# A down projection whose weight groups are stored with the moving operand as one row, loaded tile by tile, and with its waits reordered

## The diff under test

- The down buffers are stored as (tile c, column tile j, column x) in place of (j, c, x). The 512 columns that one matmul streams then lie in one row of 2 KB; before they were four rows of 512 bytes at a stride of 1,536 bytes.
- A group is loaded by one transfer per tile c, each of 512-byte rows, in place of one transfer of 1,536-byte rows (1,024 in groups of two tiles). The semaphore counts follow.
- The loads of y are issued behind those of groups 3 and 4 (in the last chunk also behind groups 19 and 20). In chunk 0 the second load of sums and the load of chunk 1's a11 follow group 3, and the rest weights follow group 10.
- In the last chunk, token tile 4 closes with groups 17, 19, 20, 18 and waits for each group as it comes to it; before it waited for all four ahead of the first.
- ScalarE and VectorE split group 18 ahead of the epilogue of tile 11, do the last chunk's remaining epilogues in the order of the token tiles, and order the casts, splits and row norms at the end of chunk 0 and the start of chunk 1 anew.

```diff
-        split_pair(down, "down0", [P, HID_TILES, DG, P])
+        split_pair(down, "down0", [P, DG, HID_TILES, P])
...
     def d_count(chunk, n):
-        return sum(d_buf(c, i) == d_buf(chunk, n) for c in range(chunk + 1) for i in range(len(D_TILES))
-                   if c < chunk or i <= n)
+        return sum(D_TILES[i][1] - D_TILES[i][0] for c in range(chunk + 1) for i in range(len(D_TILES))
+                   if d_buf(c, i) == d_buf(chunk, n) and (c < chunk or i <= n))
...
-            blocks = w_d.rearrange("(a j h) p c x -> a h p j c x", a=2, h=2)[hid_half, h, :, :, c:c + high - low, :]
-            sp.dma_start(d_rows(down_raw[b], n), blocks.rearrange("p j c x -> p j (c x)")).then_inc(d_in[b], 16)
+            blocks = w_d.rearrange("(a j h) p c x -> a h c p j x", a=2, h=2)
+            for i in range(high - low):
+                sp.dma_start(down_raw[b][:, i, :, :], blocks[hid_half, h, c + i]).then_inc(d_in[b], 16)
...
                 load_sums(0)
-                load_sums(1)
-                load_x_op(chunk + 1, "a11")
-                load_rest()
...
-            sp.wait_ge(act_spread, ACT_SPREADS * (chunk + 1))
-            sp.wait_ge(pool_spread, POOL_SPREADS * (chunk + 1))
-            for half in range(2):
-                row = chunk * FCH + half * FCH // 2
-                sp.dma_start(y[half], x1_dram[row:row + FCH // 2, :].rearrange("(t p) c -> p t c", p=P)
-                             ).then_inc(y_in, 16)
-            if last:
-                load_d(chunk, 19)
-                load_d(chunk, 20)
             for n in range(3, 19 if last else 21):
                 load_d(chunk, n)
+                if n == 3 and not last:
+                    load_sums(1)
+                    load_x_op(chunk + 1, "a11")
+                elif n == 4:
+                    if last:
+                        load_d(chunk, 19)
+                        load_d(chunk, 20)
+                    sp.wait_ge(act_spread, ACT_SPREADS * (chunk + 1))
+                    sp.wait_ge(pool_spread, POOL_SPREADS * (chunk + 1))
+                    for half in range(2):
+                        row = chunk * FCH + half * FCH // 2
+                        sp.dma_start(y[half], x1_dram[row:row + FCH // 2, :].rearrange("(t p) c -> p t c", p=P)
+                                     ).then_inc(y_in, 16)
+                elif n == 10 and not last:
+                    load_rest()
...
     def vector(dve):
...
             split_d(chunk, 17)
             if not last:
                 split_x(chunk + 1, "s3", range(HK))
+            split_d(chunk, 18)
             finish_tile(chunk, 11)
-            if last:
+            if not last:
+                split_d(chunk, 19)
+                invert(chunk, 0, HK)
+                split_x(chunk + 1, "s2", range(HK))
+                split_d(chunk, 20)
+                split_x(chunk + 1, "a22", range(HK))
+                split_rest(chunk + 1)
+                split_x(chunk + 1, "s1", range(HK))
+                finish_tile(chunk, 12)
+            else:
                 invert(chunk, 2, 3)
                 scale_row(2)
-            split_d(chunk, 18)
-            if not last:
-                invert(chunk, 0, HK)
-                split_x(chunk + 1, "s2", range(HK))
-                split_d(chunk, 19)
-                split_d(chunk, 20)
-                split_rest(chunk + 1)
-                split_x(chunk + 1, "a22", range(HK))
-                finish_tile(chunk, 12)
-                split_x(chunk + 1, "s1", range(HK))
-                finish_tile(chunk, 13)
-            else:
                 invert(chunk, 3, 4)
-                finish_tile(chunk, 12)
-                for t in range(HK, FT - 1):
-                    finish_tile(chunk, FT + t + 1)
+                for t in range(HK, FT):
+                    finish_tile(chunk, FT + t)
                     invert(chunk, t, t + 1)
...
     def tensor(pe):
...
-                last = nc.tensor.matmul(down_ps[t].rearrange("p (j x) -> p j x", x=P), inner[:, half, c, rows],
-                                        part[b][:, :, c - low, :], start=opens and i == 0,
-                                        stop=closes and i == len(parts) - 1)
+                last = nc.tensor.matmul(down_ps[t], inner[:, half, c, rows],
+                                        part[b][:, c - low, :, :].rearrange("p j x -> p (j x)"),
+                                        start=opens and i == 0, stop=closes and i == len(parts) - 1)
...
-        def close_tile(chunk, groups, t):
+        def close_tile(chunk, groups, t, waits=False):
             for n in groups:
+                if waits:
+                    pe.wait_ge(d_ready, d_split_count(chunk, n))
                 last = down(chunk, n, t, False, n == groups[-1])
...
-                closing = PASSES[2][2][-4:]
-                for n in closing:
-                    pe.wait_ge(d_ready, d_split_count(chunk, n))
+                closing = (17, 19, 20, 18)
                 for t in range(HK, FT):
-                    close_tile(chunk, closing, t)
+                    close_tile(chunk, closing, t, waits=t == HK)
```

More of the change, by code:

```diff
@@ L224, in memory @@
     with ExitStack() as down:
-        split_pair(down, "down0", [P, HID_TILES, DG, P])
+        split_pair(down, "down0", [P, DG, HID_TILES, P])
         sb(down, "between_down", [P, 10, P])
-        split_pair(down, "down1", [P, HID_TILES, DG, P])
-        split_pair(down, "down2", [P, HID_TILES, DG, P])
+        split_pair(down, "down1", [P, DG, HID_TILES, P])
+        split_pair(down, "down2", [P, DG, HID_TILES, P])
     sb(ctx, "pair_raw0", [P, 2, KT, P])
@@ L262, in memory @@
     with ExitStack() as last_down:
-        split_pair(last_down, "down3", [P, HID_TILES, DG, P])
+        split_pair(last_down, "down3", [P, DG, HID_TILES, P])
         sb(last_down, "under_down4", [P, 8, P])
-        split_pair(last_down, "down4", [P, HID_TILES, DG, P])
+        split_pair(last_down, "down4", [P, DG, HID_TILES, P])
     split_pair(ctx, "a11", [P, HK, HT])
@@ L1184, in d_released, with d_rows @@
         return d_used, chunk * len(D_RELEASES) + D_RELEASES.index(n) + 1
-    def d_part(buf, n):
+    def d_rows(buf, n):
         low, high = D_TILES[n]
-        return buf[:, :, 0:high - low, :]
-    def d_rows(buf, n):
-        return d_part(buf, n).rearrange("p j c x -> p j (c x)")
+        return buf[:, 0:high - low, :, :].rearrange("p c j x -> p (c j x)")
     def root_ranges(chunk):
@@ L1727, in scalar @@
                 copy_rest(chunk)
+                cast_w(chunk, first(0), "t3")
             rest_silu(chunk)
-            cast_w(chunk, first(0), "t3")
+            if chunk == 0:
+                cast_w(chunk, first(0), "t3")
             rest_up(chunk)
@@ L1820, in scalar @@
                 cast_x(chunk + 1, "s3", range(HK))
+            split_d(chunk, 18)
             drain(chunk, 11)
-            if last:
+            if not last:
+                cast_x(chunk + 1, "s2", range(HK))
+                split_d(chunk, 19)
+                take_roots(chunk, 0, HK)
+                split_d(chunk, 20)
+                cast_x(chunk + 1, "a22", range(HK))
+                cast_rest(chunk + 1)
+                norm_row(chunk, 0)
+                norm_row(chunk, 1)
+                cast_x(chunk + 1, "s1", range(HK))
+                drain(chunk, 12)
+                norm_row(chunk, 2)
+                norm_row(chunk, 3)
+                drain(chunk, 13)
+            else:
                 take_roots(chunk, 2, 3)
                 norm_row(chunk, 1)
-            split_d(chunk, 18)
-            if not last:
-                take_roots(chunk, 0, HK)
-                cast_x(chunk + 1, "s2", range(HK))
-                split_d(chunk, 19)
-                split_d(chunk, 20)
[L1831 to L1837, removed]
-            else:
                 take_roots(chunk, 3, 4)
                 norm_row(chunk, 3)
-                drain(chunk, 12)
-                for t in range(HK, FT - 1):
-                    drain(chunk, FT + t + 1)
+                for t in range(HK, FT):
+                    drain(chunk, FT + t)
                     take_roots(chunk, t, t + 1)
[L1845 to L1848, removed]
+                    if t == FT - 1:
+                        norm_row(chunk, t, slice(HT, HID))
+                    elif t % 2:
+                        norm_row(chunk, t)
     def vector(dve):
@@ L1937, in split_d @@
                 rest = slice(REST, 2 * REST)
-                low(down_lo[b][:, :, 0, :], down_raw[b][:, :, 0, :], down_hi[b][:, :, 0, :])
-                low(down_hi[b][rest, :, 1, :], down_raw[b][rest, :, 1, :], down_hi[b][rest, :, 1, :]
+                low(down_lo[b][:, 0, :, :], down_raw[b][:, 0, :, :], down_hi[b][:, 0, :, :])
+                low(down_hi[b][rest, 1, :, :], down_raw[b][rest, 1, :, :], down_hi[b][rest, 1, :, :]
                     ).then_inc(d_ready, 1)
@@ L2118, in vector @@
             if chunk > 0:
-                finish_tile(chunk - 1, 14)
```

(52 more changed lines are left out.)

## The computation

```python
x = L0_attn_x                                          # (2, 1024, 1024) f32
x = layernorm(x + attn(x, Wq, bq, Wk, bk, Wv, bv, Wo, bo))
xf = x / 128.0
gate = einsum('bsh,ih->bsi', xf, w_gate)               # w_gate, w_up: (2752, 1024)
up = einsum('bsh,ih->bsi', xf, w_up)
inter = trunc(clip(silu(gate) * up * 128, -128, 127)).astype(int8)
down = einsum('bsi,hi->bsh', inter, w_down)            # w_down: (1024, 2752)
x = layernorm(x + trunc(clip(down * 128, -128, 127)).astype(int8))
```

## Where the time went without the edit

| what | before |
|---|---|
| median of 3 runs (lowest to highest) | 1999.36 us (1996.41 to 2001.71) |
| profiled execution: its time, its span | 2000.65 us, 1998.8 us |
| mean granted clock of TensorE | 0.995 |
| TensorE matmuls, busy | 1948.5 us, 97% |
| VectorE, ScalarE busy | 1374.1 us (69%), 997.3 us (50%) |
| down projection, high parts (L2311) | x704, mean 399 ns, 13.6 us idle before them, until VectorE's low part (L1853) |
| down projection, low parts (L2311) | x672, mean 398 ns |
| loads of down weights (L1344) | 34 of 768 KB, 8 of 512 KB |

### Profiler output for the unedited kernel

One profiled execution on the slowest core, in us unless ns is written; L12 is line 12 of the kernel. 1 busy time (PEld: TensorE's weight loads), 2 busy tenths in 40 slices (PEclk: granted clock), 3 DMA queues, 4 the chain that ended last, 5 costly groups with the idle time before them and its releaser, 6 DMA issues.

```text
span 1998.8 us, 28598 instructions
## 1 busy us (share of the span) xinstructions
PE 1948.5 (97%) x10248; PEld 1583.3 (79%) x10248; DVE 1374.1 (69%) x1846; ACT 997.3 (50%) x1326; POOL 166.8 (8%) x92
## 2 busy tenths in 40 slices
PE   8999999999999999999999999999999999999996
PEld 6878888888877777788888887787778888887785
DVE  3234676576579967987777776388977777775386
ACT  4335666566567842644444444246564444444233
POOL 0001111112113312000000002000000000002000
PEclk9999999999999999999999999999999999999998
DMA  6458457657676468311111116737131111105233
GB/s 202 145 176 273 127 177 235 191 197 215 178 238 216 167 189 274 116 52 64 53 52 63 42 42 193 237 107 268 43 105 42 63 47 58 63 21 189 74 103 114
DMA packets 227568, 270.47 MB, mean 135 GB/s; under 512 B 106800, under 2 KB 185776, under 8 KB 223536
## 3 DMA queue, kind: packets, MB, share of 16 engines
q1 hardware_dynamic: 227504, 269.63, 41.9%
HBM read 206.68 MB, written 62.91 MB: 135 GB/s over the span
## 4 chain that ended last, share of the span: by engine, by line
PE 80%; DVE 7%; DMA 4%; SPq 3%; ACT 3%; issue 2%; ACTq 0%; DVEq 0%
PE bank L2268 38%; PE tile_ps L907 25%; PE bank L2311 12%; PE proj_ps L962 3%; DMA down_raw<-in_w_d 2%; PE pv_ps L930 1%; SPq L1279 1%; PE scores_ps L919 1%; SPq L437 1%; DMA w_raw<-in_w_qkv 1%; PE bank L1259 1%; DMA o_scratch<-o_out 1%; DMA x1t_scratch<-x_tok 1%; DVE s_lo L1853 0%; ACT k_diag L621 0%
## 5 line engine op out<-in xcount | busy, mean ns | idle before, releaser
L907 PE MATMUL tile_ps<-x_hi,w_hi 128*128 128x512 f32 x768 | 302.8, 394 | 9.5 <-DVE x_lo L755 9.3
L907 PE MATMUL tile_ps<-x_lo,w_hi 128*128 128x512 f32 x768 | 299.9, 390 | 0.0
L907 PE MATMUL tile_ps<-x_hi,w_lo 128*128 128x512 f32 x768 | 299.6, 390 | 0.0
L2311 PE MATMUL bank<-down_hi,inner 128*128 128x512 f32 x704 | 275.6, 399 | 13.6 <-DVE down_lo L1853 13.6
L760 DVE TENSOR_TENSOR w_lo<-w_raw,w_hi 128x1024 fp32r<-128x1024 f32 x96 | 127.8, 1332 | 229.0 <-ACT w_hi L609 227.4
L2311 PE MATMUL bank<-down_lo,inner 128*128 128x512 f32 x672 | 267.5, 398 | 0.0
L2268 PE MATMUL bank<-s_hi,t_hi 128*128 128x512 f32 x504 | 199.7, 396 | 3.4 <-issue 2.3
L2268 PE MATMUL bank<-s_hi,t_lo 128*128 128x512 f32 x504 | 198.2, 393 | 0.0
L2268 PE MATMUL bank<-s_lo,t_hi 128*128 128x512 f32 x504 | 196.6, 390 | 0.0
L907 PEld LDWEIGHTS tile_ps<-x_hi,w_hi 128*128 128x128 f32 x768 | 144.6, 188 | 44.4 <-DVE w_lo L760 7.7
L2311 PEld LDWEIGHTS bank<-down_hi,inner 128*128 128x128 f32 x704 | 133.4, 190 | 48.4 <-DVE down_lo L1853 16.4
(11 more groups left out here) (169 smaller groups left out, 3715.1 us busy)
## 6 DMA issues: line engine op xcount, KB each, us to landing
w_raw<-in_w_qkv SPq DMA_DIRECT2D x96, 512.0 KB, 3.7
pair_raw<-in_w_gu SPq DMA_DIRECT2D x84, 512.0 KB, 4.3
down_raw<-in_w_d SPq DMA_DIRECT2D x34, 768.0 KB, 4.5
qkv_scratch<-stage SPq DMA_DIRECT2D x96, 256.0 KB, 3.0
q_in<-qkv_scratch SPq DMA_DIRECT2D x8, 1024.0 KB, 6.6
k_in<-qkv_scratch SPq DMA_DIRECT2D x8, 1024.0 KB, 9.0
v_in<-qkv_scratch SPq DMA_DIRECT2D x8, 1024.0 KB, 11.4
o_scratch<-o_out SPq DMA_DIRECT2D x16, 512.0 KB, 7.6
```

The lines of the kernel that those rows point to most:

```text
L907: last = nc.tensor.matmul(tile_ps[s][:], w[s][:, k, :], x[:, k, :], start=(k == 0 and n == 0), stop=(k == KT - 1 and n == 2))
L2311: last = nc.tensor.matmul(down_ps[t].rearrange("p (j x) -> p j x", x=P), inner[:, half, c, rows], part[b][:, :, c - low, :], start=opens a ...
```

## Measured

About level: a run takes 0.23% more time than it did.

| | median | runs | lowest to highest |
|---|---|---|---|
| before | 1999.58 us | 9 | 1996.41 to 2003.12 |
| after | 2004.46 us | 9 | 2001.72 to 2007.23 |

The ratio is 1.0023 (95% interval 1.0012 to 1.0034): 4.9 us slower. The profiled execution has a span of 2003.3 us, 4.5 us more than before.

The account below looks back on a forecast made before the run. The prediction took TensorE to bound the kernel where the change acts, through short gaps and the pace of matmuls in the down projection. Its terms, 7 + 3 + 4 + 3 - 3 = 14 us, gave 1985 us, range 1974 to 1996.

Parts of the forecast that it names:

- Group 3, the fourth, no longer waits behind y and the sums: Chunk 0, window at 1230 us: 2.1 us idle and an estimated 1.6 us of clock come back; 3 us gain taken.
- The closing of the last chunk: Last chunk, tile 4: earlier split and groups 17, 19, 20 first recover TensorE's largest gap; 8 us, taken as 7.
- the gap and its slow clock: Last closing: all 6.4 us of TensorE's wait for a split group, plus about 1.5 us of slower clock; 8 us.
- Part of VectorE's epilogue moves into the tail: End of the last chunk: only part of this work moves into the tail, so 7 us is taken of 8.
- The moving operand as one row: Down stage: 173 matmuls in 40 us against 176 in gate/up; 5.5 us if the row is the cause, 4 counted.
- 512-byte rows in three transfers: Down group loads: slower landing, hidden behind two groups of 11 us but not always in half passes; 3 us lost.
- The estimate of 2 us more per load: Down group loads: 768 KB land in 4.5 us today, the sums' 512 KB in 512-byte rows take 5.6.
- The strongest way to slower: Half passes: about 12 groups each wait 2 us for loads, 24 us; row and chunk's end give nothing; 2013 us.
- The new order at the end of chunk 0: At the chunk's end: the new order gives perhaps 3 us more.

## Review

### Why the prediction was wrong

The forecast was 14 us faster, 1985 us with a range up to 1996; the kernel became 4.9 us slower, 2004.5 us.

**The main cause.** In chunk 0 the change puts the two loads of y (4 MB) behind the fifth weight group (group 4). The store of the sums that is issued next then lands only after 15.6 us, and SyncE, which issues all transfers in program order, stands at the load that waits for that store; the sixth group's weights (group 5) go out behind it, at 1276.5 us, and TensorE is without work for 9.2 us and slow after it. With y moved behind group 6, and nothing else altered, the changed kernel took 1993.6 us: 10.8 us came back, more than the whole loss. With y left in place and only the waiting load put behind group 5, it took 1997.2 us, 7.2 us less: so the larger part is the instruction that holds SyncE; the rest fits y's bytes in front. SyncE stood as long in the kernel before, but there it stood while TensorE still had a whole group to do: the next group's load left at 1257.8 us and TensorE did not wait for it.

One part of the main cause was not tried by itself: group 4's load and y left late (1255.3 and 1258.2 us), behind a shorter stand for an earlier store of sums, which the loads of sums and of a11, moved behind group 3 by the change, put off from 1239.4 to 1246.2 us.

- **Group 3, the fourth, no longer waits behind y and the sums, counted as 3 us gained.** This step failed. The wait did go: the window from 1230 to 1270 us is fully busy, where 37.9 us of 40 were. But y's transfers have to pass somewhere. The step looked at the one group that y had delayed and not at who would stand behind y next; chunk 0's down stage grew by 9.7 us.
- **The closing of the last chunk, counted as 7 us gained.** Right in mechanism and about right in size. Done alone in the kernel before it made chunk 1's down stage 8.5 us shorter, beside the 8 us that were expected of the gap and its slow clock; the time fell by 10.6 us (1988.5 against 1999.1 us, by the interval 7.0 to 13.8 us). In the changed kernel that stage is 10.0 us shorter, since a wait of 1.7 us behind y went there as well. The first matmuls behind the gap of 6.4 us in the kernel before, 0.43 us apart from 1964.90 to 1967.88 us, ran at a granted clock of 0.50, so the slow clock was part of the price.
- **Part of VectorE's epilogue moves into the tail, counted as 1 us lost.** Under-sized, and for another reason. The tail grew by 3.7 us because each token tile's drain now stands on ScalarE behind the root of its predecessor, for every other tile behind a row norm too, and these wait for VectorE; with the old order of the last epilogues alone, the changed kernel took 2001.6 us, 2.8 us less, and the tail was 10.5 us again. The diff showed this order, and the prediction did not read it.
- **The moving operand as one row, counted as 4 us gained.** This step failed outright. It took the difference between 173 matmuls in 40 us (down) and 176 (gate and up) for the price of the four pieces of 512 bytes. With one row the down stage still runs 173. What makes the difference stays open.
- **512-byte rows in three transfers, counted as 3 us of new waits.** Under-sized. In the kernel before, these loads alone cost 11.0 us (2010.5 against 1999.5 us); in the changed kernel, one transfer of rows of 4 to 6 KB per group gave 7.3 us back. The estimate of 2 us more per load came from the loads of the sums (512 KB in 5.6 us), which are issued in pairs or fours one behind another, so that part of their time may be queueing. It was set against the time of a group in the passes over half the token tiles, and there it about held: in the changed kernel these passes of chunk 0 wait 2.9 us for groups, and not at all with one transfer of long rows per group. The strongest way to slower, 24 us of such waits, did not come. In the kernel before with these loads the cost fell mostly elsewhere: of 8.4 us of new waits (22.0 against 13.6), 5.5 us are in the two places where a load stands behind y (2.1 grew to 5.3 us, 1.7 to 4.0 us). There SyncE took 12.5 us to issue one group's three transfers, where one issue of 0.8 us had done; the prediction had no term for the issue.
- **The new order at the end of chunk 0, counted as 3 us gained.** Not seen: between the two down stages the kernel took 0.8 us longer. One wait behind chunk 0's end grew from 2.2 to 4.4 us. It was not tried by itself.

On the price of the rows, a line of the Trainium skill, "DMA: Bandwidth & Descriptors", Specifications, gives 512 bytes or more as the transfer size for line rate. It does not price such rows by itself: with them put into the kernel before, the DMA engines were busy for 42.5% of 2011.3 us in place of 41.9% of 1998.8, by these shares an estimate of 17 us more for the same bytes. That kernel lost 11.0 us against rows of 1,024 to 1,536 bytes, with the number of transfers changed as well, so that the two are not parted here.

The same page of the Trainium skill says in "Anatomy of one DMA — SWDGE (gpsimd) path", in a note on DMA engines in general, that a wait on a semaphore happens on the issuing sequencer, before the transfer is dispatched. The trace agrees for SyncE: between 1261 and 1275.5 us SyncE issues nothing, though the buffer for the group behind the waiting load came free on the way; with the waiting load behind that group, it went out at 1265.2 us.

The three edits that were tried one by one in the changed kernel gave back 10.8, 7.3 and 2.8 us, 20.9 together. The closing's gain of 10.6 us and the measured loss of 4.9 us leave only 15.5 us to give back, so they do not simply add up; moving y behind group 6 also gave more than it undid (chunk 0's down stage took 164.9 us, 166.6 before). A kernel with y later, long rows and the old epilogues together was not run.

### What to carry to other kernels

When a large transfer is moved away from one consumer, follow the issuing engine's program down to the next instruction that waits on something queued behind that transfer, and look whether a load that TensorE needs stands behind it. In a chain of epilogues, keep the next tile's drain ahead of any instruction that waits for the last tile's statistics. Where a load is cut into more and shorter transfers, look at the time of the issue too, above all behind a large transfer. A difference in pace between two stages is no proof that the one difference you see in their operands makes it.

### What the runs showed of the hardware that was not expected

- A moving operand of four pieces of 512 bytes at a stride of 1,536 bytes went at the same pace as one row of 2 KB: 173 matmuls in a full window of 40 us with either.
- Cutting the loads of 30 MB of weights into 512-byte rows, with 118 transfers in place of 42, cost 11.0 us in a kernel that moves 270 MB and whose DMA engines are busy for 42% of the span. The median of one 256 KB transfer, 3.9 us from issue to landing, shows nothing of it; TensorE's waits do.
- With two transfers of 2 MB just ahead, single issues of 256 KB in 512-byte rows took SyncE up to 5.9 us; with nothing in front they took 0.4 to 0.5 us. Issues of 768 KB in rows of 1,536 bytes were held too, up to 4.9 us, the third behind the same two transfers in chunk 1.
- After 9.2 us without work TensorE ran at the lower clock level (granted clock 0.50) until 1292.7 us, 2.5 us more than the twelve matmuls take otherwise.
